# Scores' guard rows written by ScalarE in place of a transfer, with new orders for all engines, in an image and text fusion kernel

## The chip, the cores and the metric

The kernel runs on the 8 cores of one Trainium2 chip. Each core takes 4 of the 32 samples and never talks to another. The metric is the device time of the slowest core, in microseconds (us), as the median of several executions.

## The reference, cut to what matters

```python
h = concatenate([cls, patches @ conv_w + conv_b]) + pos_embed      # (32, 197, 128)
for i in range(4):
    y = layernorm(h, ln1_w[i], ln1_b[i])
    q, k, v = split_heads(y @ qkv_w[i] + qkv_b[i])                 # 8 heads of 16
    attn = softmax(q @ k.T * 16 ** -0.5)
    h = h + ((attn @ v) @ proj_w[i] + proj_b[i])
    y = layernorm(h, ln2_w[i], ln2_b[i])
    h = h + (gelu(y @ fc1_w[i] + fc1_b[i]) @ fc2_w[i] + fc2_b[i])
h = concatenate([layernorm(h, norm_w, norm_b), tree_embedding(x_txt)], axis=1)   # (32, 274, 128)
h = h + joint_attention_and_mlp(layernorm(h))
h = h + two_of_eight_experts(layernorm(h))
```

All data is float32 and the result has the shape (32, 274, 128).

## The kernel before, in words

Each core does three things that overlap at their seams. It embeds 4 images (3 x 224 x 224) and 4 rows of text, it runs 4 transformer layers over 4 samples (16 items, item i being layer i // 4 and sample i % 4), and it finishes with the joint attention and the experts for the 4 samples.

**The start.** An image lies in SBUF as 48 rows (3 colours by 16 pixel rows). `right_halves` (L192, ScalarE, named ACT below) copies the right half of each patch to rows 64 to 111, so that one matmul takes both halves; `embed(n, c)` (L350, TensorE, named PE) makes half of an image's 196 tokens. The patch weights come in two loads, `load_convolution` (L146). `load_small` (L171 to L173) fetches scales and biases of 4 rows each over ACT's own DMA queue; `query_key_biases_by_side` (L178, ACT) rearranges two of them, `turn_small` (L361, PE) transposes them, and `copy_small` (L302, VectorE, named DVE) leaves them in `by_column`, which `first_scaled` (L719), the first step of a layer on ACT, reads. `store_cls` (L198) is the small DMA on ACT's queue that puts the class token into `h`; the statistics of item 0 (L605, DVE) wait for it.

**One item.** DVE and POOL (GpSimd) normalise `h`, PE transposes (L813), ACT scales to `yT`, PE projects queries and keys (`project_in`, L824). They are kept in two float32r parts, high and low: `high_parts` (L728, ACT) and `low_parts` (L624, DVE). SyncE (SP) then stacks the parts by DMA into `qst` and `kst` (L521 and L528, 9 DMAs per item; 3 buffers of each), so that one matmul over 96 rows gives a score to full precision. `scores_for_max(i, u)` (L786, PE, u = 0 to 7) makes scores with queries in the partitions, DVE takes their negated maxima (L595), `turn_maxima` (L876, PE) transposes these, and `guard` (L755, ACT) copies them to SBUF:

```python
act.activation(gmax[p][:, :], av_bank[0:HEADS, turned_cols], ACT.Copy).then_inc(g_ready, 1)
```

`store_guard` (L547, SP) moves them by DMA into rows 112 and 113 of `qst`, and `scores(i, u)` (L774, PE, two matmuls for each u) makes the scores again, with keys in the partitions and the maxima subtracted by those two rows. ACT exponentiates (L701), PE forms values and denominators (L803), ACT inverts the denominators (L706 and L710), and the projection (L843), the second norm, the MLP (L859, L746, L868) and two residuals follow. `hidden` (L746) stands between two table loads of ACT, for Gelu (L741) and back (L748). Item i + 4 needs the residual of item i.

**Order.** Every engine has its own list of units, written out in the program; SP's list is an order of DMAs. An engine runs its list strictly in order, so a unit whose input is late holds up all behind it. In the lists before, `scores_for_max` of the next item mostly stands ahead of the first `scores` of an item, and SP issues the guard rows of item i behind all stack DMAs of item i + 1:

```python
L.stack_high(5)
L.stack_low(5)
L.store_guard(4)
```

Of the kernel before, what the change touches and what calls it, by code (L numbers as in the profile page):

```python
# [5 lines left out]
F32 = mybir.dt.float32  # L6
F32R = mybir.dt.float32r
# [37 lines left out]
GUARD = 112  # L45
STACK_DMAS = 16 * 9
STACKS = 3
# [43 lines left out]
def make_embeddings(nc, C, A):  # L91
# [33 lines left out]
    guard = ph.sb("guard", [128, 2])  # L125
# [81 lines left out]
    def fill_first():  # L207
# [8 lines left out]
                           base=-GUARD, pattern=[[-1, 2]], channel_multiplier=1).then_inc(set_up, 1)  # L216
# [255 lines left out]
def make_layers(nc, C, J, M, A):  # L472
# [18 lines left out]
    gmax = [ph.sb(f"gmax{p}", [HEADS, NTP], F32R) for p in range(2)]  # L491
# [17 lines left out]
    stacked, guarded = ([ph.sem(f"{n}{p}") for p in range(2)] for n in ("stacked", "guarded"))  # L509
# [228 lines left out]

    def hidden(i):
        p, l = i % 2, i // NB  # L740
        act.preload_act_table_set("gelu_and_others")  # L741
# [23 lines left out]
    def scores(i, u):  # L765
# [131 lines left out]
    L.stack_high, L.stack_low, L.store_guard, L.first_rstd, L.second_rstd, L.add_projection_bias = stack_high, stack_low, store_guard, first_rstd, second_rstd, add_projection_bias  # L897
    L.add_mlp_bias, L.low_expert_weights, L.maximum, L.first_statistics, L.first_norm, L.low_parts = add_mlp_bias, low_expert_weights, maximum, first_statistics, first_norm, low_parts
    L.values_with_bias, L.softmax_divided, L.attention_residual, L.second_norm, L.mlp_residual, L.copy_turned_weights = values_with_bias, softmax_divided, attention_residual, second_norm, mlp_residual, copy_turned_weights
    L.copy_weight_products, L.leave_layers, L.exponential, L.one_over_denominators, L.first_scaled, L.high_parts = copy_weight_products, leave_layers, exponential, one_over_denominators, first_scaled, high_parts  # L900
# [2214 lines left out]
```

## Time and profile before

| | us |
|---|---|
| median of 3 runs | 365.65 (364.77 to 377.6) |
| the profiled execution | 367.32 |
| its span, slowest core (core 6) | 365.5 |
| spans of the 8 cores | 357.5 to 365.5 |
| PE busy in the span | 326.0 |
| DVE, ACT, POOL busy in the span | 265.8, 210.9, 111.3 |

The span runs from the first to the last instruction of a core; the execution's own time is 1.8 us longer. Busy time of PE is time with at least one matmul under way. The granted clock is the share of TensorE's full clock that the records show: 1.0 is 2.4 GHz and 0.5 is 1.2 GHz.

### The profile page before, as it was taken

How to read it: one execution, taken by the hardware profiler on the slowest of the kernel's cores; microseconds unless marked ns; L12 is line 12 of the kernel's file. 1: busy time of each engine (PE TensorE's matmuls, PEld its weight loads, DVE VectorE, ACT ScalarE, POOL GpSimd, SP SyncE). 2: the span in 40 equal slices, each digit the busy share in tenths (PEclk: the TensorE clock that was granted, in tenths of full speed). 3: DMA queues.
4: the chain of work that ended last, by engine and by line, in shares of the span. 5: the costliest groups of instructions: out<-in, count | busy, mean ns of one | idle time of the engine just before them, and what ended most of it. 6: DMA issues, size and time to landing. Idle time of an engine off the chain costs nothing.

```text
span 365.5 us, 8071 instructions; the slowest of 8 cores (357.5 to 365.5 us)
## 1 busy us (share of the span) xinstructions
PE 326.0 (89%) x2879; PEld 265.9 (73%) x2879; DVE 265.8 (73%) x937; ACT 210.9 (58%) x431; POOL 111.3 (30%) x199
## 2 busy tenths in 40 slices
PE   0778998999899998989889879989899899999995
PEld 0768894876777676757767667776677799998994
DVE  6426646676887778858667766977866789999993
ACT  3114442677977987978568756766635245534431
POOL 8110110223252224552352241365665503110000
PEclk9976998699999999999889989999999999999999
DMA  6981732444515321121021112000000303041400
GB/s 123 144 125 49 209 105 73 123 112 97 177 36 149 76 64 41 34 69 47 24 69 62 35 42 70 1 4 2 1 2 1 126 0 126 2 140 17 125 16 17
DMA packets 31410, 24.98 MB, mean 68 GB/s; under 512 B 6138, under 2 KB 30051, under 8 KB 30857
## 3 DMA queue, kind: packets, MB, share of 16 engines
q1 hardware_dynamic: 30891, 24.28, 25.8%
q8 instruction: 23, 0.38, 0.5%
q10 hardware_dynamic: 478, 0.17, 0.2%
q14 instruction: 18, 0.15, 0.2%
HBM read 14.01 MB, written 0.60 MB: 40 GB/s over the span
## 4 chain that ended last, share of the span: by engine, by line
PE 42%; issue 17%; SPq 10%; POOL 9%; DMA 9%; DVE 8%; ACT 3%; POOLq 0%; DVEq 0%
PE bank L1459 7%; PE bank L1468 7%; SPq L528 6%; DMA kst<-att_parts 4%; PE bank L786 3%; PE bank L1219 3%; SPq L521 3%; DMA h<-emb_cls 3%; PE bank L803 3%; PE bank L824 3%; PE bank L774 2%; PE bank L350 2%; DVE att_xm L671 2%; DMA emb_img<-in_x_dram 2%; DVE att_negm L595 2%
## 5 line engine op out<-in xcount | busy, mean ns | idle before, releaser
L595 DVE TENSOR_REDUCE att_negm<-bank 99x2 f32<-99x394 f32 x128 | 68.8, 560 | 16.4 <-PE bank L786 15.7
L701 ACT ACTIVATE att_E<-bank 99x396 f32<-99x396 f32 (+1 forms) x128 | 59.0, 500 | 19.5 <-PE bank L774 17.1
L786 PE MATMUL bank<-kst,qst 112*99 112x396 f32 x128 | 50.1, 416 | 7.5 <-DMA kst<-att_parts 5.0
L774 PE MATMUL bank<-qst,kst 114*99 114x198 f32 (+1 forms) x256 | 49.7, 291 | 0.8 <-DMA qst<-att_gmax 0.3
L774 PEld LDWEIGHTS bank<-qst,kst 114*99 114x99 f32 (+1 forms) x256 | 37.4, 177 | 6.6 <-DMA qst<-att_gmax 1.9
L350 PE MATMUL bank<-emb_w,emb_img 112*98 112x128 f32 x128 | 25.7, 370 | 11.2 <-DMA emb_w<-in_L_tok_conv_w_dram 11.2
L786 PEld LDWEIGHTS bank<-kst,qst 112*99 112x99 f32 x128 | 21.4, 175 | 19.0 <-DMA kst<-att_parts 8.5
L350 PEld LDWEIGHTS bank<-emb_w,emb_img 112*98 112x98 f32 x128 | 24.3, 270 | 11.3 <-DMA emb_w<-in_L_tok_conv_w_dram 11.2
L552 POOL TENSOR_TENSOR att_ve<-att_mv,eps 99x2 f32<-99x2 f32 x16 | 3.4, 212 | 92.4 <-DVE att_mv L609 92.4
L803 PE MATMUL bank<-att_E,vblk 98*32 98x198 f32 (+1 forms) x512 | 28.6, 341 | 0.2
L803 PE MATMUL bank<-att_E,oblk 98*32 98x198 f32 (+1 forms) x512 | 28.5, 340 | 0.0
L1420 ACT ACTIVATE tail_mid_hi<-layers_fc 128x548 fp32r<-128x548 f32 x21 | 13.8, 659 | 16.9 <-DVE layers_fc L1372 15.4
L617 DVE TENSOR_SCALAR att_xn<-h,att_mv,att_rs 99x128 f32<-99x128 f32 x32 | 12.5, 431 | 14.0 <-POOL att_rs L555 14.0
L560 POOL TENSOR_TENSOR att_vm<-att_mm,eps 99x2 f32<-99x2 f32 x16 | 3.3, 208 | 58.4 <-DVE att_mm L663 58.1
L1459 PE MATMUL bank<-tail_u_hi,prep_ew_hi 128*128 128x274 f32 x64 | 20.9, 327 | 0.0
L748 ACT ACT_TABLE_LOAD x16 | 20.5, 1283 | 0.3
L741 ACT ACT_TABLE_LOAD x16 | 20.5, 1283 | 0.3
L1372 DVE SCALAR_TENSOR_TENSOR layers_fc<-bank,tail_eb,tail_spread 128x274 f32<-128x274 f32 x42 | 19.7, 495 | 0.9 <-PE bank L1459 0.3
L803 PEld LDWEIGHTS bank<-att_E,vblk 98*32 98x32 f32 (+1 forms) x512 | 14.4, 111 | 8.0 <-issue 1.9
L803 PEld LDWEIGHTS bank<-att_E,oblk 98*32 98x32 f32 (+1 forms) x512 | 15.0, 111 | 6.8 <-issue 2.7
L1468 PE MATMUL bank<-tail_mid_hi,prep_ew_hi 128*128 128x274 f32 x64 | 19.2, 300 | 0.0
L868 PE MATMUL bank<-layers_fc,att_mid 128*99 128x128 f32 x128 | 17.5, 279 | 1.5 <-ACT att_mid L746 1.4
(218 smaller groups left out, 812.6 us busy)
## 6 DMA issues: line engine op xcount, KB each, us to landing
qst<-att_parts SPq DMA_DIRECT2D x48, 99.0 KB, 2.6
kst<-att_parts SPq DMA_DIRECT2D x96, 49.5 KB, 2.4
tail_spread<-weights_dram SPq DMA_DIRECT2D x4, 1096.0 KB, 5.8
emb_img<-in_x_dram SPq DMA_DIRECT2D x9, 196.0 KB, 8.0
tail_ew<-in_L_ffn_w_dram SPq DMA_DIRECT2D x1, 1024.0 KB
tail_ew<-in_L_ffn_w_dram SPq DMA_DIRECT2D x2, 512.0 KB
emb_img<-in_x_dram SPq DMA_DIRECT2D x6, 98.0 KB, 4.8
layers_w_qkv<-in_L_tok_qkv_w_dram SPq DMA_DIRECT2D x1, 576.0 KB
```

Source lines behind the costliest of these rows:

```text
L350: mm = pe.matmul(patch_bank[0:TP, c * D:(c + 1) * D], img[n % BUFS][:, 7 * c:7 * c + 7, x:x + PT * (GRID - 1) + 1:PT], w[:, x, :], start=( ...
L528: sp.dma_start(kst[q][r:r + HD, j, :, :].bitcast(F32), parts[p][64 * j:64 * j + 64, part, :].bitcast(F32))\
L595: dve.tensor_reduce(negm[p][:, c_, g::PAIRS], src, AX.X, ALU.max, negate=True).then_inc(maxed, 1)
L701: act.activation(E[c_][0:nk, g, :, :], score_bank[u % 2][0:nk, 0:2 * NTP].rearrange("p (j t) -> p j t", j=2), ACT.Exp, scale=HD ** -0.5).t ...
L741: act.preload_act_table_set("gelu_and_others")
L748: act.preload_act_table_set("natural_log_exp_and_others")
L774: mm = pe.matmul(score_bank[u % 2][0:nk, j * NTP:(j + 1) * NTP], kst[q4][0:GUARD + 2, j, g, c_ * CP:c_ * CP + nk], qst[q4][0:GUARD + 2, g, :],
L786: pe.matmul(max_bank[u % 2][0:CP, 0:2 * NTP], qst[q4][0:GUARD, g, c_ * CP:(c_ + 1) * CP], kst[q4][0:GUARD, :, g, :], start=True, stop=True ...
L803: mm = pe.matmul(pv_bank[32 * g:32 * g + 32, what * NTP:(what + 1) * NTP], lhs, E[c_][0:nk, g, j, :], start=(c_ == 0 and what == 0 and j = ...
L1372: dve.scalar_tensor_tensor(out=scaled[x % 3][:, f, :], in0=hidden_bank[f][:, 0:S], scalar=C.eb1[:, e, f:f + 1], in1=spread[n % 2][:, e, :] ...
L1459: mm = pe.matmul(hidden_bank[f][:, 0:S], C.ew1s[wp][:, e, f * 128:(f + 1) * 128], us[n % 2][xp][:, :], start=(m == 0), stop=(m == 2))
L1468: mm = pe.matmul(sum_bank[:, 0:S], C.ew2s[wp][:, e, f, :], mid[x % 3][xp][:, f, :], start=False, stop=(e == NE - 1 and f == 1 and m == 2))
```

## The change

The guard rows begin at row 96 and there are 8 of them, one for each head. ACT writes them straight from PSUM into `qst`, the same 8 maxima for each of the 4 pairs of heads (8 partitions x 792 elements), and `kst` carries a single one per head in these rows, so that each head subtracts its own. `store_guard` and `gmax` are gone; `scores` waits for `g_ready` and reads 104 rows (114 before). The two table loads become units `gelu_table` and `exponential_table`, which the lists place by themselves. All lists are written anew, from the first load to the last experts.

```diff
 PARTS = 3 * 2 * HD
-GUARD = 112
+GUARD = 3 * 2 * HD
...
-    guard = ph.sb("guard", [128, 2])
+    guard = ph.sb("guard", [128, HEADS])
...
         pool.affine_select(out=guard[:, :], in_=guard[:, :], compare_op=ALU.not_equal, fill=1.0,
-                           base=-GUARD, pattern=[[-1, 2]], channel_multiplier=1).then_inc(set_up, 1)
+                           base=-GUARD, pattern=[[-1, HEADS]], channel_multiplier=1).then_inc(set_up, 1)
...
             dve.tensor_copy(C.kst[q][:, j, :, :],
-                            guard[:, j:j + 1].unsqueeze(2).broadcast_to([128, PAIRS, NTP])).then_inc(k_zero, 1)
+                            guard[:, PAIRS * j:PAIRS * j + PAIRS].unsqueeze(2).broadcast_to([128, PAIRS, NTP])).then_inc(k_zero, 1)
...
-    gmax = [ph.sb(f"gmax{p}", [HEADS, NTP], F32R) for p in range(2)]
...
-    stacked, guarded = ([ph.sem(f"{n}{p}") for p in range(2)] for n in ("stacked", "guarded"))
+    stacked = [ph.sem(f"stacked{p}") for p in range(2)]
...
-    def store_guard(i):
-        p, q = i % 2, i % STACKS
-        sp.wait_ge(g_ready, i + 1)
-        sp.dma_start(qst[q][GUARD:GUARD + 2, :, :].bitcast(F32), gmax[p][:, :].bitcast(F32)).then_inc(guarded[p], 16)
...
+    def gelu_table(i):
+        act.preload_act_table_set("gelu_and_others")
+
+    def exponential_table(i):
+        act.preload_act_table_set("natural_log_exp_and_others")
+
     def hidden(i):
         p, l = i % 2, i // NB
-        act.preload_act_table_set("gelu_and_others")
...
         for f in range(2):
             act.activation(mid[p][:, f, :], up_bank[:, f * NTP:(f + 1) * NTP], ACT.Gelu,
                            bias=C.by_column[:, 4 + f, l:l + 1]).then_inc(gelued, 1)
-        act.preload_act_table_set("natural_log_exp_and_others")
 
     def guard(i):
-        p, k = i % 2, i // 2
+        q4 = i % STACKS
         act.wait_ge(gT, i + 1)
-        if i >= 2:
-            act.wait_ge(guarded[p], 16 * k)
-        act.activation(gmax[p][:, :], av_bank[0:HEADS, turned_cols], ACT.Copy).then_inc(g_ready, 1)
+        if i >= STACKS:
+            act.wait_ge(s_sum, 8 * (i - STACKS) + 8)
+        else:
+            act.wait_ge(C.set_up, FIRST_REST + 2 * i + 1)
+        act.activation(qst[q4][GUARD:GUARD + HEADS, :, :],
+                       av_bank[0:HEADS, turned_cols].unsqueeze(1).broadcast_to([HEADS, PAIRS, NTP]), ACT.Copy)\
+           .then_inc(g_ready, 1)
...
-            pe.wait_ge(guarded[p], 16 * k + 16)
+            pe.wait_ge(g_ready, i + 1)
         if 8 * i + u >= 2:
             pe.wait_ge(exped, 8 * i + u - 1)
         for j in range(2):
             mm = pe.matmul(score_bank[u % 2][0:nk, j * NTP:(j + 1) * NTP],
-                           kst[q4][0:GUARD + 2, j, g, c_ * CP:c_ * CP + nk], qst[q4][0:GUARD + 2, g, :],
+                           kst[q4][0:GUARD + HEADS, j, g, c_ * CP:c_ * CP + nk], qst[q4][0:GUARD + HEADS, g, :],
                            start=True, stop=True)
         mm.then_inc(s_sum, 1)
...
                 load_first_qkv(sp, C, A)
                 M.load_convolution(1)
+                M.load_convolution(0)
                 sp.wait_ge(M.gap_zero, 1)
                 M.load_first_image(0)
-                M.load_convolution(0)
                 M.load_first_image(1)
                 M.load_image(1)
+                load_row_biases(sp, C, A)
                 M.load_image(2)
-                load_row_biases(sp, C, A)
                 M.load_image(3)
                 L.stack_high(0)
                 L.stack_low(0)
                 load_layer_weights(sp, C, A)
-                L.store_guard(0)
                 L.stack_high(1)
                 L.stack_low(1)
...
             @block.gpsimd
             def _(pool):
                 M.fill_first()
+                L.first_rstd(0)
                 M.fill_stacks()
-                L.first_rstd(0)
                 L.first_rstd(1)
                 L.add_projection_bias(0)
...
             def _(act):
                 act.preload_act_table_set("natural_log_exp_and_others")
-                M.load_small()
                 M.load_positions()
-                M.query_key_biases_by_side()
+                M.store_cls()
                 M.load_tokens()
                 M.right_halves(0)
-                M.store_cls()
+                M.load_small()
+                M.query_key_biases_by_side()
                 M.right_halves(1)
                 L.first_scaled(0)
                 L.high_parts(0)
+                M.copy_squares(0)
                 M.right_halves(2)
-                for u in range(0, 3):
-                    M.copy_squares(u)
-                M.right_halves(3)
+                M.copy_squares(1)
+                M.copy_squares(2)
                 L.first_scaled(1)
                 M.copy_squares(3)
+                M.right_halves(3)
                 M.copy_squares(4)
                 L.high_parts(1)
                 L.guard(0)
```

Three places of the lists, before and now. First ACT at the start of the program, behind its first table load (`emb_img` is an image, `emb_small` the small parameters, `emb_first` the class token and its position, `att_yT` the scaled input of item 0). Before:

```order
L172 DMA emb_small<-in_L_tok_fc_b_dram 4x256
L173 DMA emb_small<-in_L_tok_qkv_b_dram 4x384
L183 DMA emb_first<-in_L_tok_cls_token_dram 1x128
L184 DMA emb_first<-in_L_tok_pos_embed_dram 1x128
L185 DMA emb_pos<-in_L_tok_pos_embed_dram 98x2x128
L186 DMA emb_conv_bias<-in_L_tok_conv_b_dram 98x128
L178 ACTIVATE emb_by_side<-emb_small 4x128 x2
L166 DMA emb_tok<-in_x_txt_dram 4x77
L167 DMA emb_pw<-in_L_txt_p_dram 77x1
L192 ACTIVATE emb_img_49<-emb_img_49 48x98x8 x2
L198 DMA h<-emb_cls 1x4x128
L192 ACTIVATE emb_img_50<-emb_img_50 48x98x8 x2
```

Now:

```order
L198 DMA h<-emb_cls 1x4x128
L166 DMA emb_tok<-in_x_txt_dram 4x77
L167 DMA emb_pw<-in_L_txt_p_dram 77x1
L192 ACTIVATE emb_img_49<-emb_img_49 48x98x8 x2
L171 DMA emb_small<-in_L_tok_ln_w_dram 4x128
L171 DMA emb_small<-in_L_tok_ln_b_dram 4x128
L171 DMA emb_small<-in_L_tok_ln_w_dram 4x128
L171 DMA emb_small<-in_L_tok_ln_b_dram 4x128
L172 DMA emb_small<-in_L_tok_fc_b_dram 4x256
L173 DMA emb_small<-in_L_tok_qkv_b_dram 4x384
L178 ACTIVATE emb_by_side<-emb_small 4x128 x2
L192 ACTIVATE emb_img_50<-emb_img_50 48x98x8 x2
```

Ahead of these pieces stand four small loads before (L171) and the loads of `emb_first`, `emb_pos` and `emb_conv_bias` now. The small parameters (L171 to L173) have moved from the head of ACT's list to behind both copies of image 0, and their rearranging (L178) now stands ahead of the copies of image 1; the class token (L198) has moved to the front.

PE at the start of the program (img_49 is image 0 and img_50 image 1 here). Before:

```order
L350 MATMUL bank<-emb_w,emb_img_49 98x128 x8
L361 MATMUL bank<-ident,emb_small 128x4 x6
L361 MATMUL bank<-ident,emb_by_side 128x4 x2
L350 MATMUL bank<-emb_w,emb_img_49 98x128 x8
L368 MATMUL bank<-ident,emb_tf 77x4 x3
L372 MATMUL bank<-emb_tf,ident 77x77 x8
L350 MATMUL bank<-emb_w,emb_img_50 98x128 x8
L813 MATMUL bank<-ident,att_xn 128x99 x2
```

Now:

```order
L350 MATMUL bank<-emb_w,emb_img_49 98x128 x16
L368 MATMUL bank<-ident,emb_tf 77x4 x3
L372 MATMUL bank<-emb_tf,ident 77x77 x8
L361 MATMUL bank<-ident,emb_small 128x4 x6
L361 MATMUL bank<-ident,emb_by_side 128x4 x2
L350 MATMUL bank<-emb_w,emb_img_50 98x128 x8
L815 MATMUL bank<-ident,att_xn 128x99 x2
```

Both halves of image 0 now come in one piece, and the transposes of the small parameters (L361) stand directly ahead of the first half of image 1.

PE where item 11 begins, from the transpose of item 10's maxima (`att_negm0`) on; `qst2` and `kst2` hold item 11, `qst1` and `kst1` item 10, `att_xn0` is the normalised input of item 12. Before:

```order
L876 MATMUL bank5<-ident,att_negm0 8x99 x2
L803 MATMUL bank4<-att_E0,oblk 32x198 x8
L803 MATMUL bank4<-att_E1,vblk0 32x198 x8
L803 MATMUL bank4<-att_E1,oblk 32x198 x8
L813 MATMUL bank5<-ident,att_xn0 128x99 x2
L786 MATMUL bank2<-kst2,qst2 99x396
L774 MATMUL bank0<-qst1,kst1 99x198 x2
L774 MATMUL bank1<-qst1,kst1 99x198 x2
L786 MATMUL bank3<-kst2,qst2 99x396
L843 MATMUL bank7<-layers_w_proj,att_oT1 99x128 x2
```

Now:

```order
L878 MATMUL bank5<-ident,att_negm0 8x99 x2
L805 MATMUL bank4<-att_E1,vblk0 32x198 x8
L805 MATMUL bank4<-att_E1,oblk 32x198 x8
L776 MATMUL bank0<-qst1,kst1 99x198 x2
L776 MATMUL bank1<-qst1,kst1 99x198 x2
L815 MATMUL bank5<-ident,att_xn0 128x99 x2
L788 MATMUL bank2<-kst2,qst2 99x396
L788 MATMUL bank3<-kst2,qst2 99x396
L845 MATMUL bank7<-layers_w_proj,att_oT1 99x128 x2
L776 MATMUL bank0<-qst1,kst1 99x198 x2
```

Two units of `scores` of item 10 (bank0 and bank1 from `qst1`) now stand ahead of the first `scores_for_max` of item 11 (`kst2`), and one of the blocks of `values` (L803 before, L805 now) has moved from behind the maxima's transpose to ahead of it.

## Rows read from the trace of the kernel before

**Rows 1.** The page: the span, and busy us, share and instructions of each engine

```profile
span 365.5 us, 8071 instructions; the slowest of 8 cores (357.5 to 365.5 us)
...
PE 326.0 (89%) x2879; PEld 265.9 (73%) x2879; DVE 265.8 (73%) x937; ACT 210.9 (58%) x431; POOL 111.3 (30%) x199
```

**Rows 2.** The cores: span and mean granted TensorE clock

```profile
core 4: 357.5 us, clock 1.000
...
core 6: 365.5 us, clock 0.956
```

**Rows 3.** Windows, core 6: stretch, PE, PEld, DVE, ACT, POOL busy, clock, DMA share, GB/s

```profile
0.00:11.20 11.20, 0.00 (x0) 0.00 (x0) 6.58 (x6) 2.88 (x4) 9.61 (x24) 1.00 0.73 131
...
22.50:33.00 10.50, 7.25 (x40) 6.57 (x40) 5.42 (x29) 2.89 (x6) 0.92 (x2) 0.51 0.34 56
...
190.00:193.50 3.50, 3.36 (x15) 3.26 (x15) 2.62 (x10) 1.80 (x4) 1.59 (x3) 0.51 0.00 0
...
40.00:240.00 200.00, 185.14 (x1846) 141.24 (x1846) 142.52 (x450) 142.59 (x287) 62.15 (x121) 0.95 0.26 76
240.00:300.00 60.00, 54.99 (x418) 43.72 (x416) 45.74 (x239) 29.57 (x73) 30.71 (x44) 1.00 0.06 20
```

**Rows 4.** Timeline, 0 to 32 us: start, us, engine, line, operation [idle before <-releaser]

```profile
2.93 0.32 ACTq L173 DMA_DIRECT2D emb_small<-in_L_tok_qkv_b_dram  x1
...
6.43 0.42 ACT L178 ACTIVATE emb_by_side<-emb_small 4x128 f32<-4x128 f32 x1 [4.41 <-DMA emb_small<-in_L_tok_qkv_b_dram]
...
11.22 3.73 PE L350 MATMUL bank<-emb_w,emb_img 112*98 112x128 f32 x16 [11.22 <-DMA emb_w<-in_L_tok_conv_w_dram]
...
13.61 0.85 ACT L192 ACTIVATE emb_img<-emb_img 48x784 f32<-48x784 f32 x1 [4.77 <-DMA emb_img<-in_x_dram]
13.68 0.71 ACTq L198 DMA_DIRECT2D h<-emb_cls  x1
...
20.93 3.28 PE L350 MATMUL bank<-emb_w,emb_img 112*98 112x128 f32 x16
24.31 0.49 DVE L605 BATCH_NORM_STATS2 att_st<-h 99x6 f32<-99x128 f32 x2 [4.11 <-DMA h<-emb_cls]
...
28.87 1.67 PE L824 MATMUL bank<-att_yT,layers_w_turned 128*128 128x198 f32 x4
```

**Rows 5.** Windows behind the image loads, columns as in Rows 3

```profile
26.00:28.00 2.00, 0.59 (x2) 0.29 (x2) 1.70 (x8) 0.46 (x1) 0.16 (x1) 0.50 0.04 11
```

**Rows 6.** Timeline, 185 to 191 us, where item 12 begins

```profile
185.78 1.28 ACT L748 ACT_TABLE_LOAD   x1
...
186.96 1.24 SPq L528 DMA_DIRECT2D kst<-att_parts  x2
...
187.03 0.88 PE L803 MATMUL bank<-att_E,oblk 98*32 98x198 f32 x16
187.14 0.33 ACT L755 ACTIVATE att_gmax<-bank 8x198 fp32r<-8x198 f32 x1
...
188.24 0.65 SPq L547 DMA_DIRECT2D qst<-att_gmax  x1
...
189.16 0.68 PE L843 MATMUL bank<-layers_w_proj,att_oT 128*99 128x128 f32 x4 [1.25 <-DVE att_oT L649]
...
190.14 0.65 PE L774 MATMUL bank<-qst,kst 114*99 114x198 f32 x2 [0.29 <-DMA qst<-att_gmax]
...
190.59 0.53 PE L786 MATMUL bank<-kst,qst 112*99 112x396 f32 x1
...
190.83 0.50 ACT L701 ACTIVATE att_E<-bank 99x396 f32<-99x396 f32 x1 [2.11 <-PE bank L774]
```

**Rows 7.** Timeline, 173 to 177 us, where item 11 begins

```profile
175.23 0.36 PE L813 MATMUL bank<-ident,att_xn 99*128 99x99 f32 x2 [0.94 <-DVE att_xn L617]
...
175.92 0.42 PE L786 MATMUL bank<-kst,qst 112*99 112x396 f32 x1 [0.33 <-DMA kst<-att_parts]
```

**Rows 8.** The page's costliest groups: busy, mean ns of one, idle before and its releaser

```profile
L774 PEld LDWEIGHTS bank<-qst,kst 114*99 114x99 f32 (+1 forms) x256 | 37.4, 177 | 6.6 <-DMA qst<-att_gmax 1.9
```

More of the change, by code:

```diff
@@ L2005, in _ @@
                 J.square_norms(2)
+                J.joint_norm(3)
                 J.joint_residual(0)
@@ L2280, in _ @@
                 L.one_over_denominators(9)
+                L.exponential(10, 0)
+                L.exponential(10, 1)
                 L.first_scaled(12)
-                for u in range(0, 5):
-                    L.exponential(10, u)
+                L.exponential(10, 2)
+                L.exponential(10, 3)
                 L.high_parts(12)
+                L.exponential(10, 4)
                 L.exponential(10, 5)
@@ L2484, in _ @@
-                L.scores(1, 3)
-                L.project_values(2)
-                L.scores_for_max(2, 3)
-                L.scores_for_max(2, 4)
                 L.scores(1, 4)
                 L.scores(1, 5)
+                L.values(1, 0, 0)
+                L.scores(1, 6)
+                L.scores_for_max(2, 3)
                 L.turn_second(0)
-                L.values(1, 0, 0)
+                L.scores_for_max(2, 4)
+                L.project_values(2)
+                pe.wait_ge(L.lo, 8)
@@ L2570, in _ @@
                 L.project_in(6)
+                L.scores(4, 4)
+                L.scores(4, 5)
+                L.values(4, 0, 0)
                 L.scores_for_max(5, 2)
-                L.scores(4, 4)
-                L.project_values(5)
-                L.scores(4, 5)
-                L.scores_for_max(5, 3)
-                L.scores(4, 6)
-                L.scores_for_max(5, 4)
-                L.turn_second(3)
-                L.values(4, 0, 0)
-                L.scores_for_max(5, 5)
-                L.mlp_up(3)
+                L.scores(4, 6)
@@ L2582, in _ @@
+                L.scores_for_max(5, 3)
+                L.turn_second(3)
+                L.values(4, 0, 1)
+                L.scores_for_max(5, 4)
+                pe.wait_ge(L.lo, 14)
+                L.mlp_up(3)
+                L.scores_for_max(5, 5)
+                L.project_values(5)
+                L.scores(4, 7)
                 L.scores_for_max(5, 6)
                 L.scores_for_max(5, 7)
-                L.scores(4, 7)
                 L.mlp_down(3)
                 L.turn_maxima(5)
-                L.values(4, 0, 1)
@@ L2600, in _ @@
+                L.scores(5, 4)
                 L.scores_for_max(6, 3)
-                L.scores(5, 4)
+                for u in range(5, 8):
+                    L.scores(5, u)
                 L.scores_for_max(6, 4)
-                L.scores(5, 5)
-                L.scores_for_max(6, 5)
-                L.scores(5, 6)
                 L.turn_second(4)
                 L.project_values(6)
-                L.scores(5, 7)
-                L.scores_for_max(6, 6)
+                L.scores_for_max(6, 5)
@@ L2811, in _ @@
                 L.scores_for_max(13, 3)
-                L.scores(12, 7)
                 L.scores_for_max(13, 4)
@@ L2815, in _ @@
                 L.mlp_up(11)
-                for u in range(5, 8):
-                    L.scores_for_max(13, u)
+                L.scores_for_max(13, 5)
+                L.scores(12, 7)
+                L.scores_for_max(13, 6)
+                L.scores_for_max(13, 7)
                 L.mlp_down(11)
@@ L2875, in _ @@
                 L.scores(14, 7)
+                L.scores_for_max(15, 7)
+                L.values(14, 0, 1)
+                pe.wait_ge(L.maxed, 128)
                 L.turn_joint_weights()
                 L.turn_second(13)
+                pe.wait_ge(L.v_ready, 32)
+                L.turn_maxima(15)
                 L.values(14, 1, 0)
@@ L2891, in _ @@
                 L.scores(15, 5)
-                L.values(15, 0, 0)
                 J.gram_products(0)
                 L.scores(15, 6)
+                L.scores(15, 7)
+                L.values(15, 0, 0)
                 L.turn_second(14)
-                L.scores(15, 7)
                 L.values(15, 0, 1)
```

849 lines of the change are left out of this document (431 added, 418 removed).

## The prediction

> **What bounds the kernel now.** I read the page's busy times first, then the cores, then windows, then the timeline at the places where TensorE (PE) stands still. PE is busy for 326.0 of 365.5 us, the other engines for far less [rows 1], so the end comes earlier only if PE waits less or its clock stays up. The idle 39.5 us lie like this on core 6, the slowest: 11.2 us before the first matmul, while weights and the first image arrive; 10.5 - 7.25 = 3.3 us at 22.5 to 33; 200 - 185.14 = 14.9 us over 40 to 240, the sixteen items; 5.0 us over 240 to 300 [rows 3]; the rest in other gaps of the first 40 us and in the stores at the end.
>
> The clock is a second bound. Core 4 ran at full clock throughout and took 357.5 us, core 6 had 0.956 on average and took 365.5 [rows 2]. The loss sits in stretches at about half: 22.5 to 33 and 190 to 193.5, both at 0.51 [rows 3]. The second begins just behind a stall: PE waits 1.25 us for `oT` ahead of L843 and 0.29 us for the guard rows ahead of L774 [rows 6]. I read it so that a stall costs its own length and, at times, half of the 3.5 us behind it, 1.7 us.
>
> **The guard rows, on ACT.** 16 copies of 8x198 elements become 16 writes of 8x792. The trace has no such form. A copy of 8x198 took 0.33 us and an exponential of 99x396 took 0.50 [rows 6]: (0.50 - 0.33) / 198 = 0.86 ns for an element of a partition, so 792 elements come to 0.33 + 594 x 0.00086 = 0.84 us. The copy of 48x784 at 0.85 us [rows 4] is the nearest row and says the same; I take 0.84. The bounds are 0.33 (free size costs nothing) and 4 x 0.33 = 1.3. So ACT gains 16 x 0.51 = 8.2 us of work (0 to 16). Over 40 to 240 it is busy for 142.6 of 200 us [rows 3], so this lies in its idle time. If that cover were gone it would cost the 8.2 us.
>
> **The guard rows, on SP.** 16 DMAs go, and with them a wait in SP's list. At item 12 the whole path stands in the trace: ACT has the maxima of item 11 at 187.14 + 0.33 = 187.47; SP is issuing stack DMAs until 188.20, issues the guard at 188.24, and the first `scores` run at 190.14 [rows 6]. That is 2.67 us, which becomes the 0.51 us by which the write is longer: `scores` can start some 2.2 us earlier in each item. What is late next? PE is nearly full, so an earlier start only helps where PE has a hole. The stack DMAs still take 9 issues and a landing, and `scores_for_max` still waits for them. At item 12 it ran at 190.59, and the last stack DMA, issued by 188.20, cannot have landed much sooner.
>
> **What the new order makes of it.** I counted PE's lists, for items 2 to 15, from the transpose of one item's maxima to the first `scores_for_max` of the next: 1 unit of `scores` stands there before, 19 now. A unit is two matmuls with weight loads of 177 ns each [rows 8], 0.35 us, so the 18 more could fill 18 x 0.35 = 6.4 us of waiting. At item 11 that works: two units (0.7 us) go ahead of L813 and L786, which waited 0.94 and 0.33 us [rows 7]. At item 12 the list has one unit as before, and nothing is filled. About half of the other items also gave up a block of `values` from that stretch, which now stands ahead of the transpose and was cover itself. I therefore take half, -3.2 us. The bounds are -6.4 and, where a unit ahead holds back what stands behind it, +2. I add -0.8 for the clock, half of one 3.5 us stretch at half speed: core 6 shows three such stretches between 170 and 222 us, of which the one of rows 3 stands for all, and shorter stalls may spare one or not.
>
> **The start.** Here the new order looks worse. The six small loads now go out on ACT's queue behind both copies of image 0, that is from 13.61 + 0.85 = 14.5 us on. When early, such a load is quick: L173 was issued at 2.93 and its reader ran at 6.43, 3.5 us later. Behind the image loads it is not: the class token, 2 KB on the same queue, was issued at 13.68 and its reader ran at 24.31 [rows 4], and from 26 us on the DMA engines are idle, with a share of 0.04 [rows 5]. It looks as if whatever ACT issues after 13 us comes out behind the loads that SP has queued. I give the small loads the same arrival, 24.3 us. ACT holds L178 in front of the copies of image 1, so: L178 twice, 0.8, to 25.1; first copy of image 1, 0.85, to 26.0; PE's first half of image 1, 3.3, to 29.3; L813, 0.6, and the scaling, 0.5, with the rest of the queue between them, to 30.6. The projection L824 then starts 1.7 us later than the 28.87 of before [rows 4]. The class token, issued at about 7 us now, gives nothing back, since PE waits for the small loads in any case. Between 20 and 25 us PE stands, where it did image 1 before. I take +1.7. The bounds: with the 3.5 us of the early load the small loads are there at 14.5 + 2.3 (six issues of 0.4) + 3.5 = 20.3, PE never stops and L824 starts near 26, -2.9; if they come only with the end of all loads at 26, +3.4.
>
> The Trainium skill (DMA: Bandwidth & Descriptors, "Queues, rings and completion order") says that each DMA engine takes turns between the rows of SP and ACT, a packet at a time. By that rule the small loads would pass the backlog and the lower bound would hold. The class token's 10.6 us speak against it, and I follow the row; the rule's outcome is the first rival.
>
> **Parts at nothing.** Patch weights ahead of the first image: the same bytes have to be there before the first matmul, which waited for the weights until 11.22 [rows 4] and will now wait for the image and its 0.85 us copy, +-0.5. POOL's `fill_stacks` behind the first `first_rstd`: its zeros are needed only at the first stack. Table loads as own units: they stand at the same places but for the last few items. 104 rows for 114 in the matmul: its time goes by columns here. Experts and joint part: order changed within the 5.0 us of idle PE, +-1.5.
>
> **The sum.** 367.3 us for the profiled execution (365.5 span and 1.8 around it) + 1.7 - 3.2 - 0.8 = 365.0, that is -2.3. The profiled execution is 1.7 us above the median of 365.65; from the median I get 363.4.
>
> **The rivals.**
> 1. *ACT's queue passes SP's.* The start gives -2.9 in place of +1.7, with the layers at -4.0: -6.9, 358.8 us. For it speak the early load and the rule above, against it the class token.
> 2. *The waits only move.* The layers give nothing, because PE's idle time there belongs to the stack DMAs and the residuals of each item, and only the start's +1.7 is left: 367.3 us. For it speaks item 12, where one unit stands in front as before.
> 3. *The layers give all.* All 6.4 us are filled and the three slow stretches go (3 x 1.7 = 5.1), with the start at +1.7: -9.8, 355.9 us. For it speaks core 4, which needed 8 us less at full clock [rows 2]; against it that core 4 has the same list and the same stalls.
> 4. *The longer write holds PE (slower).* ACT ended its table load at 185.78 + 1.28 = 187.06 and did the copy at once; a 0.84 us write ends at 187.98. The block of `values` that covers it on PE ends at 187.91 [rows 6]. So the cover is just used up. From the point where the write ends later than this block, the first `scores` waits, and `scores_for_max` of the next item, formerly ahead, waits behind it. If ACT is 0.6 us late on average, 14 x 0.6 = 8.4 us, with the start +10.1: 375.8 us.
>
> **How the numbers follow.** Forecast 0.43, rival 1 0.15, rival 2 0.22, rival 3 0.12, rival 4 0.08. The likeliest is 363.4 us. The bounds of its own terms run from 363.4 - 4.6 (start) - 3.2 (filling) to 363.4 + 1.7 + 5.2; both ends together are unlikely. From 357 to 370 us I hold the forecast, rivals 1 and 2, and leave out most of rivals 3 and 4. About 2% (7.3 us) is what a measurement of this kernel can tell from no change: faster than 358.3 takes most of rival 3 and a part of rival 1, 0.14; slower than 373 takes rival 4, 0.07; 0.79 is between.
>
> **What would show it.** In the profile after: the write L755 at 0.8 to 0.9 us; `small` arriving at ACT's L178 at 24 to 25 us, PE idle for about 4 us ahead of L361, and the first L824 at 30 to 31 us; PE's idle time over 40 to 240 us down from 14.9 to about 11.5; no wait of L774 for a DMA, but waits of L786 for `kst` left. The prediction is wrong in its start if L178 runs before 21 us, wrong in the layers if PE's idle time there does not fall or if it falls below 9, and wrong about ACT if the first `scores` of the items wait for L755 by 0.5 us or more.

## The result, and the profile after

The changed kernel takes 370.38 us (median of 20 runs, 366.65 to 391.08), the kernel before 365.59 us (20 runs). The ratio is 1.012, with a 95% interval of 1.009 to 1.015: slower by 1.2%, where 363.4 us was forecast. The profiled execution took 369.52 us. Some executions, 391.08 among them, show a lower granted clock on the cores of a die and take longer; the medians contain them, the ratios do not.

The page, and two of the cores (span, mean granted clock):

```profile
span 367.7 us, 8059 instructions; the slowest of 8 cores (360.0 to 367.7 us)
...
PE 324.1 (88%) x2879; PEld 263.6 (72%) x2879; DVE 269.6 (73%) x937; ACT 219.2 (60%) x431; POOL 111.8 (30%) x199
```

```profile
core 4: 367.7 us, clock 0.955
...
core 6: 360.0 us, clock 0.973
```

ACT is busy 8.3 us longer than in [rows 1]. No core keeps its full clock any more; core 4 did in [rows 2]. The windows of core 4, columns as in [rows 3]:

```profile
20.00:40.00 20.00, 13.63 (x90) 13.25 (x90) 5.16 (x30) 5.81 (x11) 4.86 (x11) 0.57 0.44 65
40.00:240.00 200.00, 186.90 (x1905) 141.99 (x1903) 151.42 (x480) 155.22 (x295) 65.72 (x122) 0.98 0.27 79
240.00:300.00 60.00, 53.95 (x390) 43.22 (x389) 43.88 (x223) 28.83 (x69) 29.25 (x44) 0.94 0.06 20
```

PE idles 13.1 us over the items (14.9 in [rows 3]), and 6.05 us over 240 to 300 (5.0 before). Over all eight cores these are means of 12.6 (15.9 before) and 5.6 (4.7 before). So the layers improved, and something behind them got worse.

Three marks on PE's timeline show where: the first projection (first L826), the transpose of the first expert rows (first L1157 that reads `layers_b_v`), and the end of the last matmul. Means over the 8 cores of the profiled executions:

| us | start to first projection | to the expert transpose | to the last matmul |
|---|---|---|---|
| before | 28.9 | 243.0 | 85.6 (85.5 to 85.6) |
| after | 31.8 | 238.7 | 89.7 (86.3 to 93.1) |
| difference | +2.9 | -4.3 | +4.1 |

These are means of the cores in one execution each. The metric goes by the slowest core, so they show where time went and need not add up to the 4.8 us between the medians. The second mark stands behind the stall that is shown below: the -4.3 contains that stall, and the +4.1 only what came after it.

**The start.** Timeline of core 4 after, in parts (columns as in [rows 4], which it answers):

```profile
12.81 6.55 PE L350 MATMUL bank<-emb_w,emb_img 112*98 112x128 f32 x32 [12.81 <-ACT emb_img L192]
...
17.40 0.19 DVE L258 CAST emb_tf<-emb_tok 4x77 f32<-4x77 int32 x1 [5.76 <-DMA emb_tok<-in_x_txt_dram]
...
21.01 0.52 PE L368 MATMUL bank<-ident,emb_tf 4*77 4x4 f32 x3 [1.65 <-DVE emb_tf L274]
...
27.54 0.73 ACT L178 ACTIVATE emb_by_side<-emb_small 4x128 f32<-4x128 f32 x2 [12.55 <-DMA emb_small<-in_L_tok_qkv_b_dram]
...
28.41 0.77 PE L361 MATMUL bank<-ident,emb_small 4*128 4x4 f32 x6 [4.68 <-ACT emb_by_side L178]
...
34.06 1.69 PE L826 MATMUL bank<-att_yT,layers_w_turned 128*128 128x198 f32 x4
```

The small loads come when L178 runs, at 27.54 us here and at 23.7 to 26.8 on the other cores. PE stands for them, 4.68 us here, and before that for the tokens, 1.65 us here and 0 to 1.1 on the others.

**Ahead of the experts.** The same timeline at 272 us:

```profile
272.59 2.35 DVE L1066 TENSOR_SCALAR layers_b_v<-h,joint_mv,joint_rs 99x128 f32<-99x128 f32 x3
...
272.71 1.07 POOL L1051 TENSOR_TENSOR h<-h,tail_ew 99x384 f32<-99x384 f32 x1 [0.16 <-DVE tail_ew L1113]
...
273.87 0.99 POOL L1053 TENSOR_TENSOR h<-h,tail_b 99x384 f32<-99x384 f32 x1
...
275.00 0.46 PE L1157 MATMUL bank<-ident,layers_b_v 99*128 99x99 f32 x3 [1.85 <-DVE layers_b_v L1066]
```

and in the kernel before (core 6), the same three instructions of DVE, PE's transpose, and the first of POOL's two additions:

```profile
275.08 0.84 DVE L1063 TENSOR_SCALAR layers_b_v<-h,joint_mv,joint_rs 99x128 f32<-99x128 f32 x3
...
275.98 0.46 PE L1154 MATMUL bank<-ident,layers_b_v 99*128 99x99 f32 x3 [0.30 <-DVE layers_b_v L1063]
...
276.92 0.99 POOL L1048 TENSOR_TENSOR h<-h,tail_ew 99x384 f32<-99x384 f32 x1
```

Normalising three blocks takes DVE 2.35 us in place of 0.84 while POOL makes two additions of 99x384 elements beside it, and PE waits 1.85 us in place of 0.30 (1.82 to 1.85 on all cores). The first L1066 took 0.35 us, the second 1.02 and the third 1.15; each of the last two ended 0.08 to 0.09 us behind one of the additions. In POOL's list the unit that makes both (`add_attention(1)`) had moved ahead of a small one. What follows on the clock stands in the windows of core 7, behind its stall at 266 to 268 us, and of core 6, which had the same stall:

```profile
267.00:269.00 2.00, 1.02 (x4) 0.94 (x5) 0.92 (x1) 0.27 (x1) 1.66 (x2) 0.52 0.00 0
269.00:281.00 12.00, 12.00 (x48) 9.98 (x47) 3.46 (x26) 4.31 (x13) 0.00 (x0) 0.51 0.00 1
```

```profile
268.00:270.00 2.00, 0.27 (x3) 0.27 (x4) 1.67 (x2) 0.33 (x1) 1.92 (x3) 1.00 0.00 0
270.00:282.00 12.00, 11.43 (x79) 9.19 (x77) 6.87 (x51) 4.61 (x14) 1.88 (x4) 1.00 0.25 81
```

In 12 us core 7 did 48 matmuls at a clock of 0.51 (1.2 GHz) and core 6 did 79 at 1.00 (2.4 GHz). From the transpose to the last matmul core 7 needed 93.1 us, core 6 86.3. Seven of the eight cores had such a stretch here; before, none had one between 240 and 300 us.

### The profile page after: what moved, and what is told of

The parts are those of the page before. It is cut to its first block, busy times and chain, and to the rows that moved or that the text cites. A ratio compares the mean times of both kernels' runs of the same rounds, so it can differ in the third digit from the quotient of the medians.

```text
span 367.7 us, 8059 instructions; the slowest of 8 cores (360.0 to 367.7 us)
## 1 busy us (share of the span) xinstructions
PE 324.1 (88%) x2879; PEld 263.6 (72%) x2879; DVE 269.6 (73%) x937; ACT 219.2 (60%) x431; POOL 111.8 (30%) x199
## 4 chain that ended last, share of the span: by engine, by line
PE 32%; issue 25%; DVE 14%; POOL 12%; DMA 8%; SPq 5%; ACT 2%; ACTq 0%; POOLq 0%; DVEq 0%
PE bank L1462 6%; PE bank L1471 6%; DMA emb_small<-in_L_tok_qkv_b_dram 3%; SPq L527 3%; DMA kst<-att_parts 2%; DVE att_xm L665 2%; POOL att_rs L549 2%; DMA emb_img<-in_x_dram 2%; POOL att_rm L557 2%; PE bank L805 2%; PE bank L1215 2%; DVE att_negm L589 2%; PE bank L350 2%; POOL h L572 2%; PE bank L788 1%
## 5 line engine op out<-in xcount | busy, mean ns | idle before, releaser
L589 DVE TENSOR_REDUCE att_negm<-bank 99x2 f32<-99x394 f32 x128 | 68.3, 560 | 16.9 <-PE bank L788 16.1
L788 PE MATMUL bank<-kst,qst 96*99 96x396 f32 x128 | 48.7, 405 | 7.2 <-DMA kst<-att_parts 4.6
L776 PE MATMUL bank<-qst,kst 104*99 104x198 f32 (+1 forms) x256 | 45.6, 281 | 0.8 <-ACT att_E L695 0.5
L776 PEld LDWEIGHTS bank<-qst,kst 104*99 104x99 f32 (+1 forms) x256 | 34.9, 169 | 9.0 <-ACT qst L755 2.5
L350 PE MATMUL bank<-emb_w,emb_img 112*98 112x128 f32 x128 | 24.9, 366 | 12.8 <-ACT emb_img L192 12.8
L546 POOL TENSOR_TENSOR att_ve<-att_mv,eps 99x2 f32<-99x2 f32 x16 | 4.5, 282 | 94.9 <-DVE att_mv L603 94.9
L788 PEld LDWEIGHTS bank<-kst,qst 96*99 96x99 f32 x128 | 20.3, 166 | 17.4 <-DVE att_negm L589 7.4
L805 PE MATMUL bank<-att_E,vblk 98*32 98x198 f32 (+1 forms) x512 | 28.7, 342 | 0.2
L805 PE MATMUL bank<-att_E,oblk 98*32 98x198 f32 (+1 forms) x512 | 28.5, 341 | 0.0
L611 DVE TENSOR_SCALAR att_xn<-h,att_mv,att_rs 99x128 f32<-99x128 f32 x32 | 14.7, 499 | 11.3 <-POOL att_rs L549 11.3
L805 PEld LDWEIGHTS bank<-att_E,vblk 98*32 98x32 f32 (+1 forms) x512 | 14.0, 111 | 8.2 <-issue 3.0
L805 PEld LDWEIGHTS bank<-att_E,oblk 98*32 98x32 f32 (+1 forms) x512 | 14.8, 111 | 7.0 <-issue 2.5
L1462 PE MATMUL bank<-tail_u_lo,prep_ew_hi 128*128 128x274 f32 x64 | 18.6, 291 | 0.0
```

Of the source, the lines that this page charges most:

```text
L350: mm = pe.matmul(patch_bank[0:TP, c * D:(c + 1) * D], img[n % BUFS][:, 7 * c:7 * c + 7, x:x + PT * (GRID - 1) + 1:PT], w[:, x, :], start=( ...
L589: dve.tensor_reduce(negm[p][:, c_, g::PAIRS], src, AX.X, ALU.max, negate=True).then_inc(maxed, 1)
L611: dve.tensor_scalar(xn[p][:, c_, :], h[:, n, c_, :], mv[p][:, c_, 0:1], rs[p][:, c_:c_ + 1], ALU.subtract, ALU.mult).then_inc(normed, 1)
L788: pe.matmul(max_bank[u % 2][0:CP, 0:2 * NTP], qst[q4][0:GUARD, g, c_ * CP:(c_ + 1) * CP], kst[q4][0:GUARD, :, g, :], start=True, stop=True ...
L805: mm = pe.matmul(pv_bank[32 * g:32 * g + 32, what * NTP:(what + 1) * NTP], lhs, E[c_][0:nk, g, j, :], start=(c_ == 0 and what == 0 and j = ...
L1462: mm = pe.matmul(hidden_bank[f][:, 0:S], C.ew1s[wp][:, e, f * 128:(f + 1) * 128], us[n % 2][xp][:, :], start=(m == 0), stop=(m == 2))
```

## The experiments

The first theory (A) was that the start and this stall share the loss, the start holding more of it. All times are medians; each ratio is to the kernel before on the same chip, with its 95% interval. The runs went over several chips, so a difference of two medians is good to about 1 us (the kernel before had medians of 365.59 to 366.25 on them).

**1. The small loads alone, early.**

```diff
+                M.load_small()
                 M.load_positions()
+                M.query_key_biases_by_side()
                 M.store_cls()
                 M.load_tokens()
                 M.right_halves(0)
-                M.load_small()
-                M.query_key_biases_by_side()
```

> The changed kernel with one thing of its start undone: the six small loads and the rearranging that waits for them stand at the head of ScalarE's list again, everything else as changed. Theory A (the small loads, issued at 14 us behind what SyncE has queued, hold the start): they are there at 6 to 7 us, L178 runs then, TensorE's idle time at 20 to 40 us falls from 4.9-7.8 to 1.5-3 us per core, the first L826 comes at 26 to 29 us in place of 30.2-34.1, and the time falls from 370.4 by 3 us of idle and about 1.7 us of half clock to 365.5 (364 to 367). Rival B (the tokens or the second image would have been late anyway): L826 stays at 30 or later and the time above 368.5. Rival C (the loss lies in the layers, from ScalarE's longer guard write): the start gets earlier but the time is given back, 369 to 370.5.

Measured: 370.62 us, 1.014 (1.008 to 1.019). Nothing gained, and the first projection stayed at 30.8 to 34.3 us: rival B. Core 4:

```profile
20.41 0.19 DVE L258 CAST emb_tf<-emb_tok 4x77 f32<-4x77 int32 x1 [5.22 <-DMA emb_tok<-in_x_txt_dram]
...
24.01 0.52 PE L368 MATMUL bank<-ident,emb_tf 4*77 4x4 f32 x3 [5.16 <-DVE emb_tf L274]
```

The small loads are early, but ACT waits for them (until 9.24 us) ahead of the tokens' issue, so the tokens come at 20.41 us and PE waits for them instead.

**2. The whole start of the kernel before** (all five lists up to the first projection).

> The changed kernel with the whole start of the kernel before on all five engines (first loads, small loads, class token, order of the first image and of its patch weights, transposes of the small parameters between the halves of image 0), from the first projection on as changed. Theory A: first projection at 27 to 30 us, time 364.5 (363 to 366.5); if it is more than 1 us faster than the kernel with the small loads early, the order of patch weights and image costs as well (first matmul at 11.2 in place of 12.8 us). Rival C: 369 to 370.5.

Measured: 368.59 us, 1.008 (1.005 to 1.011), first projection at 26.9 to 29.8 us. So the new start costs 1.8 us, and most of the loss is left. The expectation of 364.5 was wrong: theory A gave the start too much.

**3. The guard write alone**, in the lists of before (no `store_guard`, `guard` and `scores` as in the change).

> The kernel before with ScalarE's guard write alone: 8 guard rows written from PSUM, no guard DMA, all lists of the kernel before (without the guard DMA in SyncE's). Theory A (the write is harmless, and what it gains is small as long as scores_for_max of the next item stands ahead of scores): 363.5 to 365.8, TensorE's idle time at 40 to 240 us down by 0.5 to 2 us from 14.7-16.8. Rival C (0.82 us in place of 0.33 holds TensorE): 367 to 371. Rival D (the write gives the whole 3 us by itself, the new order nothing): 362 to 363.

Measured: 366.13 us, 1.003 (1.000 to 1.007), idle of PE over 40 to 240 us 16.3 on average (15.9 before), where 0.5 to 2 us less was expected. The write does no harm and, alone, no good.

**4. Two neighbours of POOL's list exchanged** in the changed kernel:

```diff
                 X.expert_rstd(0)
-                J.add_attention(1)
                 J.one_over_query_norms(2)
+                J.add_attention(1)
```

> The changed kernel with two neighbours in GpSimd's list exchanged: one_over_query_norms(2) ahead of add_attention(1), as the kernel before has them. Theory A (a new stall of 1.85 us per core ahead of the experts of sample 0 comes from L1066 on VectorE running beside the 99x384 additions of GpSimd): the three L1066 take 0.85 us in place of 2.35, TensorE waits 0.3 us there in place of 1.85, idle time at 240 to 300 us falls from 5.2-6.0 to about 4.2, some of the half clock at 268 to 294 us goes, and the time is 368.0 (366.5 to 369.2). Rival E (the stall comes from VectorE's new order, joint_norm(3) ahead): it stays and the time is 370 to 371.

Measured: 365.25 us, 0.997 (0.995 to 1.000). This one exchange gives back 5.1 us, more than the 2.4 expected. The whole of L1066 into `layers_b_v` (the lines grouped, count, busy, mean ns), first of the changed kernel, then of this one, and PE's wait in this one:

```profile
L1066 DVE TENSOR_SCALAR layers_b_v<-h,joint_mv,joint_rs 99x128 f32<-99x128 f32 x6 | 3.2, 594 | 0.0
```

```profile
L1066 DVE TENSOR_SCALAR layers_b_v<-h,joint_mv,joint_rs 99x128 f32<-99x128 f32 x6 | 1.7, 344 | 0.0
```

```profile
270.73 0.46 PE L1157 MATMUL bank<-ident,layers_b_v 99*128 99x99 f32 x3 [0.34 <-DVE layers_b_v L1066]
```

The half-clock stretch at 268 us is gone on all cores, though six of them still lose 1.7 us of clock near 285 us (see run 12), and the last part takes 86.3 to 88.0 us. Theory A fell in its weights: the small exchange is worth 5.1 us and the start 1.8.

**5. The same contention put into the kernel before**, by one unit moved:

```diff
                 X.expert_rstd(0)
+                J.add_attention(1)
                 J.joint_rstd(3)
                 J.one_over_query_norms(2)
-                J.add_attention(1)
```

> The kernel before with one GpSimd unit moved: add_attention(1) directly behind expert_rstd(0), ahead of joint_rstd(3) and one_over_query_norms(2), which puts the 99x384 addition beside VectorE's L1063 as in the changed kernel. Theory F (contention of the two engines, and half clock behind the stall): the three L1063 into layers_b_v take 2.3 us in place of 0.84, TensorE waits 1.5 us more at its transpose and loses 1.7 to 6.8 us to a half-clock stretch in the 20 us after it; from this transpose to the last matmul 88.5 to 91 us in place of 85.5, time 369 (367.5 to 371). Rival G (the stall costs its own length and the clock drops have other causes): 86.5 to 87.5 us, time 367 to 367.8. Rival H (moving the unit does nothing here): 366.

Measured: 371.40 us, 1.019 (1.014 to 1.024), that is +5.5 us, a little more than expected. Core 0:

```profile
273.39 2.34 DVE L1063 TENSOR_SCALAR layers_b_v<-h,joint_mv,joint_rs 99x128 f32<-99x128 f32 x3
...
273.55 1.03 POOL L1048 TENSOR_TENSOR h<-h,tail_ew 99x384 f32<-99x384 f32 x1 [0.22 <-DVE tail_ew L1110]
...
275.79 0.46 PE L1154 MATMUL bank<-ident,layers_b_v 99*128 99x99 f32 x3 [1.80 <-DVE layers_b_v L1063]
```

All eight cores lose 3.4 us to a half-clock stretch behind it, and the last part takes 88.3 to 89.0 us, 88.6 on average (85.6 before). With the 1.5 us of the stall that is 4.5 of the 5.5 us. The move also makes `joint_rstd(3)` later, which this run does not separate.

**6. Exchange and start of before together.**

> The changed kernel with both undone: the two GpSimd neighbours exchanged and the whole start of the kernel before. Theory F: the two gains add, -5.1 and -1.8 us from 370.4 to 363.5 (362 to 365), first projection at 27 to 30 us, from the transpose of the experts' first rows to the last matmul 86 to 88 us. Rival (the granted clock gives part of it back elsewhere): 365 to 366.5.

Measured: 363.13 us, 0.994 (0.990 to 0.997), as expected. What is left of the change in it, the guard write with the new orders behind the start, is worth -2.5 us. In the profiled execution that is a gain and a loss: from the first projection to the experts' transpose the cores took 238.7 us on average (243.0 before), and from there to the last matmul 86.7 (85.6 before).

**7. The new orders alone**, with the guard rows by DMA as before.

> The changed kernel's lists with the guard rows of the kernel before: 2 rows, written by ACT into gmax and moved by a DMA that SyncE issues behind the stack DMAs of the next item, as it did before. Theory F (the order needs the direct write, since units of scores now stand ahead of the next item's scores_for_max): TensorE waits for the guard DMA at each item, idle time at 40 to 240 us up from 12.5 to 20-35 us, time 378 to 392. Rival I (the order alone gives the gain in the layers, the write nothing): idle 12 to 14 us, time 370.

Measured: 389.03 us, 1.066 (1.060 to 1.072), with 13 us more between the first projection and the experts than before, on average over the cores. The page's group of `scores` (busy, mean ns of one, idle before, and its releaser with its part), core 4:

```profile
L778 PE MATMUL bank<-qst,kst 114*99 114x198 f32 (+1 forms) x256 | 47.4, 292 | 23.8 <-DMA qst<-att_gmax 23.2
```

With units of `scores` ahead of the next item's maxima, PE stands for the transfer at nearly every item, 23.2 us in 15 waits. So neither the write (run 3) nor the order gives the gain; only both do.

**8. Tokens and small loads early**, with the exchange. In ACT's list `load_small`, `load_tokens`, `load_positions`, `query_key_biases_by_side`, `store_cls`; in POOL's, `fill_stacks` ahead of `first_rstd(0)`.

> The changed kernel with the two GpSimd neighbours exchanged, and in the start three things: small loads and then the tokens at the head of ScalarE's queue, ahead of positions, and GpSimd's fill_stacks ahead of the first first_rstd again; TensorE's and SyncE's lists as changed. With the small loads alone at the head TensorE waited 5.2 us for the tokens. Theory J (the tokens, issued behind the wait for the small loads, held the start there): the tokens are there before 12 us, VectorE is done with them before 19 us, TensorE goes on without a gap behind image 0, the first projection runs at 27 to 29.5 us, and the time is 362.5 to 364.5. Rival K (then the second image or the class token is late): first projection at 30 or later, 365 to 366.

Measured: 358.69 us, 0.981 (0.975 to 0.987). The first projection comes at 24.8 to 28.0 us, earlier than expected, and so was the time, 3.8 us below the fastest that was expected. Core 3, the slowest:

```profile
20.51 0.34 PE L368 MATMUL bank<-ident,emb_tf 4*77 4x4 f32 x3 [0.43 <-DVE emb_tf L274]
...
28.00 1.69 PE L826 MATMUL bank<-att_yT,layers_w_turned 128*128 128x198 f32 x4
```

**9. That start without the exchange.**

> The changed kernel with the early start alone (small loads, then tokens at the head of ScalarE's queue, fill_stacks ahead of first_rstd(0)), GpSimd's neighbours as changed. If the two costs are separate, as theory F and J say: first projection at 25 to 28 us as in the run before, the stall ahead of the experts and its half clock as in the changed kernel, time 358.7 + 5.1 = 363.8 (362.5 to 365.5). Rival (they are one: with the start early the stall costs little): 359 to 361.

Measured: 364.87 us, 0.996 (0.993 to 0.999), as expected. The costs are separate: the start gives 5.5 us here and 6.6 us with the exchange, the exchange 5.1 and 6.2.

**10. The tokens alone early**, the small loads as changed.

> The changed kernel with the tokens alone at the head of ScalarE's queue, the small loads still behind the copies of image 0. Theory J (two arrivals hold the start one behind the other, and moving one leaves the other): TensorE no longer waits for the tokens (1.65 us) but then for L178 until 24 to 28 us, first projection at 30 to 34 us, time 369.5 to 371. Rival (the tokens alone held it): first projection at 26 to 29, time 366 to 367.5.

Measured: 370.12 us, 1.013 (1.007 to 1.018), first projection at 29.6 to 34.1. Runs 1 and 10 each move one of two late arrivals and gain nothing; run 9 moves both, and `fill_stacks` with them, whose part no run here shows.

**11. A second place of the same contention.** In run 8 the L611 of item 3 stand beside POOL's `add_projection_bias`; here that unit, the next one and `later_turned_weights(1)` move behind `second_rstd(0)` and `add_mlp_bias(0)`.

> The kernel with early tokens and exchanged neighbours, and one GpSimd move more: add_projection_bias(1) and (2) and later_turned_weights(1) behind second_rstd(0) and add_mlp_bias(0). Theory F (a second place of the same contention: the two L611 of item 3 take 1.43 us in place of 0.60 beside L564, TensorE then waits 1.0 us for the first maxima of item 1, and a half-clock stretch of 3.4 us follows at 56 to 70 us on 4 of 8 cores): the L611 take 0.6 us, the wait is 0.2 to 0.5 us, the stretch goes, time 358.7 - 0.8 - up to 3.4 = 356.5 (354.5 to 358.2). Rival L (the moved units are late for what waits for them, or the wait stays): 358.5 to 360.

Measured: 359.12 us, 0.979 (0.975 to 0.984): no different from run 8, where 356.5 was expected. The place itself behaves as said, in run 8 (core 3) and here (core 4):

```profile
53.04 1.44 DVE L611 TENSOR_SCALAR att_xn<-h,att_mv,att_rs 99x128 f32<-99x128 f32 x2 [1.08 <-POOL att_rs L549]
...
56.06 0.90 PE L788 MATMUL bank<-kst,qst 96*99 96x396 f32 x2 [0.98 <-DVE att_negm L589]
```

```profile
50.87 0.60 DVE L611 TENSOR_SCALAR att_xn<-h,att_mv,att_rs 99x128 f32<-99x128 f32 x2 [1.08 <-POOL att_rs L549]
...
53.21 0.90 PE L788 MATMUL bank<-kst,qst 96*99 96x396 f32 x2 [0.29 <-DVE att_negm L589]
```

The half-clock stretch near 60 us, on four cores in run 8, is left on one. Seven of the eight cores took 349.5 to 353.4 us (352.5 to 357.2 on all eight in run 8). One, core 4, stalled again at 59 us, lost 3.4 us of clock behind it and 5.1 us more from 183 us on, and its 358.7 us sets the time of that execution. Whether that goes with the move is open.

**12. A third place** (`one_over_query_norms(3)` ahead of `add_attention(2)`), on top of run 11.

> As the run before, with one exchange more: one_over_query_norms(3) ahead of add_attention(2) and expert_rstd(2). Theory F (third place: the three L1066 into layers_b_proj take 1.6 us in place of 0.85 beside L1051, TensorE waits 1.06 us at 285, a half-clock stretch of 1.7 us follows on most cores; the kernel before has a part of it): they take 0.85 us, the wait falls to 0.3 us, time 0.7 to 2.4 us below the run before. Rival: joint_residual(2) or what follows is late by the 0.85 us of the exchange, and the time is the same within 0.5 us.

Measured: 356.27 us, 0.973 (0.969 to 0.977), the fastest here. That is 2.9 us below run 11, whose median contains one execution of 372.52 us; without it the difference is 1.6 us, as expected. The L1066 into `layers_b_proj` of run 11 and of this one:

```profile
L1066 DVE TENSOR_SCALAR layers_b_proj<-h,joint_mv,joint_rs 99x128 f32<-99x128 f32 x6 | 2.4, 461 | 0.0
```

```profile
L1066 DVE TENSOR_SCALAR layers_b_proj<-h,joint_mv,joint_rs 99x128 f32<-99x128 f32 x6 | 1.7, 338 | 0.0
```

The last part now takes 85.7 to 85.9 us on every core. The kernel before has this contention too (465 ns on average), but no half-clock stretch behind it.

## Why the prediction was wrong

The forecast was -2.3 us: start +1.7, layers -3.2, clock -0.8, experts and joint part nothing. The median came out at 370.38, beyond 370, the upper end of the range, and the change makes the kernel slower where it was to be faster. Going back to the kernel before step by step, the exchanged neighbours are worth 5.1 us (run 4), the start 2.1 (run 6 against run 4), and what is left -2.5 (run 6 against the kernel before). Three such steps add up to the whole by construction; what checks them are run 2, with 1.8 us for the start, and run 5, with 5.5 us for the same stall put into the kernel before.

- **The step that failed** is "Experts and joint part: order changed within the 5.0 us of idle PE, +-1.5". It asked how much idle time PE had there, and not which instruction of POOL now ran beside which of DVE. The stall was longer by 1.55 us, at the edge of the bound; with the clock behind it the cost was 5.1 us. Runs 4 and 5 show it from both sides.
- **What held DVE.** Two of the three L1066 took 1.02 and 1.15 us in place of 0.34, each until an addition of POOL had ended (1.07 and 0.99 us). The Trainium skill, SBUF — State Buffer, section "SBUF: two separate sides", says that VectorE and GpSimd share one pair of ports as an exclusive lock, which a GpSimd instruction, or a VectorE one in a two-port mode, holds for its whole length. The trace agrees for the additions. It does not for POOL's powers of 99x3: beside one of 0.96 us three L1063 took 0.86 us in the kernel before, so the size or the kind of POOL's instruction mattered here; which of the two, no run separates. That DVE's waiting is this lock rests on the page; that it comes from the neighbour on POOL, runs 4 and 5 show. The prediction weighed neither.
- **The clock term** (-0.8) had the wrong reach. It weighed the stalls that go and none that comes. Over 40 to 240 us the mean of the cores' granted clocks rose, from 0.98 to 0.99; over 20 to 40 us it fell from 0.90 to 0.66, and over 240 to 300 us from 1.00 to 0.92. For whole cores it is 0.955 to 0.973, against 0.956 to 1.000. The price that it gave to a stall at half clock, 1.7 us, was too small as well: here it was up to 6.8 us.
- **The start** (+1.7 us of time) was right in size, in part by luck. The small loads came at 23.7 to 27.5 us (forecast 24 to 25), and PE waited 4.68 us ahead of L361 (forecast 4). The first projection was later than forecast, 30.2 to 34.1 against 30 to 31. The prediction did not see the second late arrival, the tokens: with the small loads early again, its own cause taken away, the time stayed (run 1, 370.62). And the first matmul, put at nothing with 0.5 us either way, came 0.8 us later on average (11.9 for 11.2).
- **Rival 1** fell. The loads issued at 14.1 to 16.1 us did not pass SP's backlog. The Trainium skill, DMA: Bandwidth & Descriptors, "Queues, rings and completion order", lets the queues of SP and ACT take turns on each DMA engine. Whether or not they did, that gave no quick passage: the last of the small loads was in use 11.4 us after its issue, and the tokens 9.3.
- **The layers** held in size and in mechanism. Idle time fell by 3.3 us on average (forecast 3.2), and runs 3 and 7 show that the gain needs the direct write and units of `scores` ahead together. With the clock's part, 4.0 us less was forecast; from the first projection to the experts' transpose the cores took 4.3 us less in run 6 and 5.3 less in run 4, on average in one profiled execution each. The half that the forecast took of the filling was an estimate: blocks of `values` went out of the stretch at nine of the 14 items, and not at half of them. That the medians of run 6 show only -2.5 us comes from behind the layers, where 1.1 us are lost (86.7 against 85.6): this too belongs to the experts' part that was put at nothing. Run 12 brings that part to 85.8.
- **Rivals 2 and 3** fell too: run 6 shows 4.3 us gained in the layers, where rival 2 had none, and against rival 3 the idle time fell by 3.3 us and not 6.4, and six of run 6's eight cores still lose 3.4 to 5.1 us of clock near 60 us.
- **The write** took 0.82 us (forecast 0.84) and ACT's 8.3 us of added work (forecast 8.2) lay in its idle time. Rival 4 fell: it had `scores` wait 8.4 us in all. On core 4 the weight loads of `scores` waited for the write 2.5 us in all, 5 times (2.3 to 2.5 us on every core); these five come to the 0.5 us each that the prediction had set as its mark, the other eleven items show none:

```profile
L755 ACT ACTIVATE qst<-bank x16: 818/819/822, 53.6 to 234.7; 8x792 fp32r<-8x792 f32 x16
```

```profile
  ACT qst L755: 2.5, 5
```

## What to carry to other kernels

When lists are reordered, look for pairs of VectorE and GpSimd instructions that newly run side by side on large tiles, just ahead of a TensorE wait; an exchange of two neighbours moved this kernel by 5 us either way. Price a stall of 1 to 2 us on a nearly full TensorE with its clock, not with its length. And where two inputs of a stage arrive late one behind the other, moving one shows nothing: look for the next arrival before judging the first.

## What was not expected of the hardware

- Which of VectorE's instructions waited: TENSOR_SCALAR from SBUF to SBUF, beside additions of 99x384 (1.02 and 1.15 us for 0.34) and of 99x256 (1.44 for 0.60, two of them). In run 1 they waited beside memsets too, 2.64 us for two at 27.63 us, for 0.59 in the changed kernel. Beside GpSimd's powers of 99x3, which take 0.86 to 0.96 us, they did not (0.86 us for three), and SCALAR_TENSOR_TENSOR from PSUM did not beside a copy of 128x64 (0.74 us for two, where one takes 0.41 as a rule). The powers, kernel before, core 6:

```profile
276.10 0.96 POOL L1044 TENSOR_TENSOR joint_rn<-joint_nsq,half 99x3 f32<-99x3 f32 x1
276.16 0.86 DVE L1063 TENSOR_SCALAR tail_ew<-h,joint_mv,joint_rs 99x128 f32<-99x128 f32 x3 [0.23 <-POOL joint_rs L1020]
```

- The blocking goes both ways: in run 4 an addition of 99x384 (L1053, at 285 us) took 1.70 us in place of 1.00, beside the last L1066 and the three L1100 behind it, which are TENSOR_SCALAR too.
- The same stall of about 1.8 us was followed by 1.7 to 6.8 us of lost clock on seven cores and by none on core 6. What decides that no run here shows.
- Why a load of some KB on ACT's queue takes about 10 us behind SP's image loads was not taken apart. Nor was `fill_stacks`, which moved in runs 8 and 9 together with the loads.
